# Token mix of an adaLN attention + channel-mix block: computed from the PSUM bank instead of from two SBUF copies

**Trace summary.** How to read it: one execution, slowest core, us unless ns; L and a number is a source line. 1 busy time by engine, 2 the same in 40 slices (tenths; PEclk the granted TensorE clock), 3 DMA queues, 4 the chain that set the end, 5 groups by cost and what they waited for, 6 DMA issues and landing times.

```text
span 128.5 us, 2320 instructions
## 1 busy us (share of the span) xinstructions
PE 113.9 (89%) x718; PEld 92.0 (72%) x718; DVE 99.8 (78%) x328; ACT 83.6 (65%) x166; POOL 57.4 (45%) x121
## 2 busy tenths in 40 slices
PE   5899899989999999499977999499977999999980
PEld 4647659867888788469756788469756788696860
DVE  5868725984998599949998599949995499499791
ACT  3354797369786974779547974779547928643560
POOL 4522044704670865439280865439380357035330
PEclk9999999999999999999999999999999999999999
DMA  3750795000000020000200020000200200002005
GB/s 97 219 135 3 268 298 136 0 0 0 0 3 0 5 82 3 0 3 11 76 0 0 0 82 0 0 5 7 75 0 3 82 8 0 0 0 82 0 5 163
DMA packets 9964, 5.93 MB, mean 46 GB/s; under 512 B 848, under 2 KB 9696, under 8 KB 9952
## 3 DMA queue, kind: packets, MB, share of 16 engines
q1 hardware_dynamic: 9936, 5.78, 15.6%
q10 hardware_dynamic: 16, 0.00, 0.0%
HBM read 3.68 MB, written 2.11 MB: 45 GB/s over the span
## 4 chain that ended last, share of the span: by engine, by line
PE 54%; DVE 33%; issue 6%; POOL 2%; DMA 2%; ACT 1%; DVEq 0%; POOLq 0%
PE pv L747 17%; DVE scores L552 9%; PE scores L727 7%; DVE xrT L491 6%; PE bank_c L618 6%; PE bank_a L738 5%; DVE xs L590 5%; DVE st L448 4%; PE pv L616 4%; PE bank_c L616 3%; PE scores L692 2%; PE scores L698 2%; PE scores L697 2%; POOL rstd L244 2%; DMA xs<-in_L_attn_x_dram 2%
## 5 line engine op out<-in xcount | busy, mean ns | idle before, releaser
L317 ACT ACTIVATE xn<-xs,sh,rstd 128x128 f32<-128x128 f32 x56 | 23.9, 497 | 13.3 <-POOL sh L255 13.3
L747 PEld LDWEIGHTS pv<-ftok,pT 128*128 128x128 f32 x256 | 29.8, 191 | 3.3 <-issue 3.3
L747 PE MATMUL pv<-ftok,pT 128*128 128x129 f32 x256 | 29.9, 274 | 0.0
L552 DVE CUSTOM_DVE_ANT_0 scores<-scores,bias 128x512 f32<-128x512 f32 x32 | 21.3, 717 | 1.0 <-PE scores L698 0.7
L250 POOL TENSOR_SCALAR ve<-mv 128x2 f32<-128x2 f32 (+1 forms) x21 | 4.1, 193 | 38.7 <-DVE mv L454 38.2
L332 ACT ACTIVATE pT<-scores 128x512 f32<-128x512 f32 x32 | 17.0, 592 | 2.8 <-PE scores L727 2.8
L253 POOL TENSOR_TENSOR rstd<-ve,neg_half 128x2 f32<-128x2 f32 (+1 forms) x21 | 16.9, 806 | 1.8
L448 DVE BATCH_NORM_STATS2 st<-xs 128x6 f32<-128x128 f32 x64 | 14.8, 282 | 1.5 <-DMA xs<-in_L_attn_x_dram 0.9
L692 PE MATMUL scores<-fT_hi 128*128 128x512 f32 x32 | 15.3, 479 | 0.0
L485 DVE TENSOR_TENSOR dT<-h2T 128x512 f32<-128x512 f32 (+1 forms) x9 | 5.7, 633 | 11.6 <-ACT h2T L323 11.5
L305 POOL TENSOR_TENSOR fT_lo<-fT,fT_hi 128x512 fp32r<-128x512 f32 x7 | 9.7, 1390 | 7.1 <-ACT fT_hi L328 7.1
(11 more groups left out here) (103 smaller groups left out, 213.3 us busy)
## 6 DMA issues: line engine op xcount, KB each, us to landing
xs<-in_L_attn_x_dram SPq DMA_DIRECT2D x7, 256.0 KB, 5.8
out_dram<-ys SPq DMA_DIRECT2D x7, 256.0 KB, 2.3
gates<-gate_dram SPq DMA_DIRECT2D x1, 896.0 KB, 4.9
xs<-in_L_attn_x_dram SPq DMA_DIRECT2D x2, 128.0 KB, 2.2
wm<-in_L_wmod_dram SPq DMA_DIRECT2D x1, 256.0 KB, 3.2
out_dram<-ys SPq DMA_DIRECT2D x2, 128.0 KB, 2.2
wm<-in_L_wmod_dram SPq DMA_DIRECT2D x1, 128.0 KB, 2.3
wa<-in_L_attn_W_dram SPq DMA_DIRECT2D x1, 64.0 KB, 2.7
```

The costliest lines, as they stand in the source:

```text
L317: ins = act.activation(dst[:, j], xs[:, b, j], ACT.Identity, scale=rs[:, j:j + 1], bias=sh[:, j:j + 1])
L552: dve.tensor_tensor_reduce(E[i][:], E[i][:], bias[:, (NT - 1 - i) * P:(NT - 1 - i) * P + S], 1.0, LOWEST, ALU.add, ALU.max, mx[:, i:i + 1] ...
L747: mm = pe.matmul(O[h][:, j * (D + 1):(j + 1) * (D + 1)], pT[:, k, blk(2 * h + j)], ftok[:, k], start=(k == 0 and j == 0), stop=(k == NT - ...
```

**Old kernel.**

| what | value |
| --- | --- |
| time, median of 3 runs | 131.18 us (130.48 to 134.66) |
| span of the profiled execution | 128.5 us |
| granted TensorE clock, mean | 1.000 |
| PE, DVE, ACT, POOL busy | 113.9, 99.8, 83.6, 57.4 us |
| start of the score shift matmuls (L727) on the chain of waits, t = 1 to 7 | 28.08, 40.91, 55.40, 69.90, 84.39, 98.88, 110.96 us |
| last step: h2T by ScalarE / the four exps / first PV matmul | 111.31 to 112.07 / 111.97 to 113.97 / 113.08 us |
| tail: h2T of the second half starts / its xkT ends | 120.77 / 122.55 us |

**Reference program.**

```python
h = layernorm(x) * (1 + ca) + sa
x = x + ga * attention(h)            # f = h@W + b; softmax(f f^T + bias) f
h = layernorm(x) * (1 + cb) + sb     # x is now normalised again: xn2
h_prev = concat([0, h[:, :-1]])      # the token before
xr = mu_r * h + (1 - mu_r) * h_prev  # the token mix
xk = mu_k * h + (1 - mu_k) * h_prev
x = x + gb * sigmoid(xr @ W_r.T) * (square(relu(xk @ W_k.T)) @ W_v.T)
```

**Modification.**

`h2T` and `dT` are gone. Seven small GpSimd operations make per-feature columns once: `now = mu*(1+cb)`, `before = (1-mu)*(1+cb)`, and column 0 of `u` as `mu*sb`. For each batch ScalarE reads the bank of transposes twice and writes `u = before*bank + sb` for k and for r, shifted by one token, into a buffer of the batch's own. VectorE forms `xkT = now*bank + u` and `xrT` likewise, with the bank (PSUM) as its first operand. In steps 1 to 6 ScalarE's part moves from between the second and third exp to behind the fourth; in step 7 it stays ahead of the exps. `k` waits for `xrT` too, since the mix now reads the bank that `k` overwrites.

```diff
+            def mix_columns():
+                pool.wait_ge(w_in, 80)
+                pool.wait_ge(dve_mod, 2)
+                pool.tensor_scalar(one_less[:], vecs[:, 1:3], -1.0, 1.0, ALU.mult, ALU.add).then_inc(pool_one_less, 1)
+                for n, mu in ((0, mu_k_col), (1, mu_r_col)):
+                    pool.tensor_scalar(now[:, n], modT[:, :, 3], mu, 1.0, ALU.mult, ALU.mult).then_inc(pool_mix, 1)
+                    pool.tensor_scalar(u[:, :, n, 0], modT[:, :, 2], mu, 1.0, ALU.mult, ALU.mult).then_inc(pool_mix, 1)
+                pool.wait_ge(pool_one_less, 1)
+                for n in range(2):
+                    pool.tensor_scalar(before[:, n], modT[:, :, 3], one_less[:, 1 - n:2 - n], 1.0, ALU.mult,
+                                       ALU.mult).then_inc(pool_mix, 1)
 ...
-            def scaled_h2T(b):
-                act.wait_ge(pe_h2T, b + 1)
-                at_least(act, dve_xr, b)
-                modulate(h2T[:, 1:S + 1], h2T_bank(b)[:], b, 2, act_h2T)
+            def previous_token(b, cols, src, n):
+                act.wait_ge(pe_h2T, n + 1)
+                for m in range(2):
+                    act.activation(u[:, b, m, cols.start + 1:cols.stop + 1], src, ACT.Identity,
+                                   scale=before[:, m, b:b + 1], bias=modT[:, b, 2:3]).then_inc(act_u, 1)
 ...
                 if t == LAST:
                     tanh(t - 2, slice(0, S), r_bank(t - 2)[:])
-                    scaled_h2T(t - 1)
+                    previous_token(t - 1, slice(0, S), h2T_bank(t - 1)[:], t - 1)
 ...
                     exp(t, 0)
                     exp(t, 1)
-                if is_mixed(t - 1) and t < LAST:
-                    scaled_h2T(t - 1)
                 if 0 <= t:
                     exp(t, 2)
                     exp(t, 3)
+                if is_mixed(t - 1) and t < LAST:
+                    if t == 1:
+                        act.wait_ge(pool_mix, 6)
+                    previous_token(t - 1, slice(0, S), h2T_bank(t - 1)[:], t - 1)
 ...
-            def mixed_tokens(n, cols, prev):
-                dve.wait_ge(act_h2T, n + 1)
-                at_least(dve, dve_xr, n)
-                nxt = slice(prev.start + 1, prev.stop + 1)
-                dve.tensor_tensor(dT[:, cols], h2T[:, nxt], h2T[:, prev], ALU.subtract).then_inc(dve_d, 1)
-                dve.wait_ge(dve_d, n + 1)
+            def mixed_tokens(n, b, cols, src):
+                if n == 0:
+                    dve.wait_ge(pool_mix, 6)
+                dve.wait_ge(act_u, 2 * (n + 1))
                 at_least(dve, pe_k, min(n, LAST))
-                dve.scalar_tensor_tensor(xkT[:, cols], dT[:, cols], mu_k_col, h2T[:, prev], ALU.mult,
+                dve.scalar_tensor_tensor(xkT[:, cols], src, now[:, 0, b:b + 1], u[:, b, 0, cols], ALU.mult,
                                          ALU.add).then_inc(dve_xk, 1)
                 at_least(dve, pe_r, min(n, LAST))
-                dve.scalar_tensor_tensor(xrT[:, cols], dT[:, cols], mu_r_col, h2T[:, prev], ALU.mult,
+                dve.scalar_tensor_tensor(xrT[:, cols], src, now[:, 1, b:b + 1], u[:, b, 1, cols], ALU.mult,
                                          ALU.add).then_inc(dve_xr, 1)
 ...
             def k_of(b):
                 pe.wait_ge(dve_xk, b + 1)
-                pe.wait_ge(act_h2T, b + 1)
+                pe.wait_ge(dve_xr, b + 1)
 ...
                     for h in range(2):
+                        if t == LAST and h == 1:
+                            pe.wait_ge(dve_xr, LAST)
```

More of the change, by code:

```diff
@@ L108, in adaln_attention_channelmix_kernel @@
         xn2 = sb("xn2", [P, NT, D])
-        h2T = sb("h2T", [P, S + 1])
-        dT = sb("dT", [P, S])
+        one_less = sb("one_less", [P, 2])
+        now = sb("now", [P, 2, B])
+        before = sb("before", [P, 2, B])
+        u = sb("u", [P, B, 2, S + 1])
         xkT = sb("xkT", [P, S])
@@ L149, in adaln_attention_channelmix_kernel @@
             sem(n) for n in ("dve_st2", "dve_mv2", "dve_last_xn2", "pool_ve2", "pool_rstd2", "pool_sh2"))
-        act_xn2, pe_h2T, act_h2T, dve_d, dve_xk, dve_xr = (
-            sem(n) for n in ("act_xn2", "pe_h2T", "act_h2T", "dve_d", "dve_xk", "dve_xr"))
+        act_xn2, pe_h2T, act_u, dve_xk, dve_xr, pool_one_less, pool_mix = (
+            sem(n) for n in ("act_xn2", "pe_h2T", "act_u", "dve_xk", "dve_xr", "pool_one_less", "pool_mix"))
         pe_k, act_relu, act_ka, pool_wv, pe_r, act_tanh, pe_v, dve_gv, pool_y, dve_y, stored = (
@@ L285, in add_mix @@
                                    ALU.add).then_inc(pool_y, 1)
-            pool.wait_ge(dve_const, 2)
+            pool.wait_ge(dve_const, 1)
             rstd1_of(0)
             for t in STEPS:
+                if t == 0:
+                    mix_columns()
                 if is_mixed(t - 2):
@@ L421, in _ @@
                         normalize(xn2, t, blocks(h), rstd2, sh2, act_xn2)
-            act.wait_ge(dve_xr, LAST)
             for h in range(2):
@@ L426, in _ @@
                     tanh(LAST - 1, slice(0, S), r_bank(LAST - 1)[:])
-                act.wait_ge(pe_h2T, LAST + h + 1)
-                modulate(h2T[:, 1 + h * H:1 + (h + 1) * H], E[h][:, 0:H], LAST, 2, act_h2T)
+                previous_token(LAST, half(h), E[h][:, 0:H], LAST + h)
             for h in range(2):
@@ L436, in _ @@
             dve.memset(neg_half[:], -0.5).then_inc(dve_const, 1)
-            dve.memset(h2T[:, 0:1], 0.0).then_inc(dve_const, 1)
             dve.memset(ones_r[:].bitcast(F32), 1.0).then_inc(dve_const, 1)
@@ L572, in _ @@
                 if t == LAST:
-                    mixed_tokens(t - 1, slice(0, S), slice(0, S))
+                    mixed_tokens(t - 1, t - 1, slice(0, S), h2T_bank(t - 1)[:])
                 if is_mixed(t - 2) and t + 2 >= B:
@@ L596, in _ @@
             normalize(xn2, LAST, 1, mv2, rstd2, pool_rstd2, 2 * LAST + 1, dve_last_xn2)
-            mixed_tokens(LAST, half(0), half(0))
-            mixed_tokens(LAST + 1, half(1), half(1))
+            for h in range(2):
+                mixed_tokens(LAST + h, LAST, half(h), E[h][:, 0:H])
             gated_v(LAST - 1, slice(0, S), v_bank(LAST - 1)[:])
@@ L764, in last_r @@
                 pe.wait_ge(dve_xr, LAST + h + 1)
-                pe.wait_ge(act_h2T, LAST + h + 1)
                 each_block(blocks(h), lambda j: E[h][:, blk(j % 2)], lambda j: xrT[:, blk(j)], wrT, pe_r)
```

**Forecast.** It took the chain of waits through VectorE, where the mix ends late, to bound steps 2 to 5. Terms: 131.2 - 5.2 (steps 2 to 5) + 0.6 (step 7) - 0.35 (tail) = 126.2 us, range 125.0 to 128.5.

**Outcome.** The edit saved 3.6% of the run time.

The changed kernel takes 126.85 us (median of 4 runs, 126.03 to 128.50) against 131.17 us before. The ratio is 0.9637, 95% interval 0.9567 to 0.9707: faster by 3.6%. The forecast was 126.2 us, range 125.0 to 128.5. The profiled execution is the one of 128.50 us: some executions of either kernel run for a stretch at a lower TensorE clock, take over 1.5% longer than the fastest, and are left out of the ratio.

The account below looks back on a forecast made before the run.

Parts of the forecast that it names:

- step 7: Last step: the extra ScalarE pass ahead of the exps, which already pace the attention matmuls, loses 0.6 us.
- steps 2 to 5: Four middle steps: each falls from 14.49 to about 13.2 us, 4 x 1.3 = 5.2 us gained.
- VectorE's mix, and not TensorE, sets steps 2 to 5: Attention output is ready at 74.27 us, but VectorE reads it only after xrT ends at 76.67.
- the mix would start about 4.0 us into the step: Two ScalarE passes end near 73.9 us; two VectorE operations then end near 75.35, 1.3 us earlier than 76.67.
- SBUF access shared with GpSimd: Fused operations take 1.79 and 1.76 us beside ys and fT_lo, against 0.75 in step 1, both inputs in SBUF.
- an input in PSUM frees them: VectorE operations with one PSUM input run fast beside GpSimd, about 0.7 us each.
- the score pass: Evidence for the new operations' time: with one input in PSUM it averages 717 ns over all 32, also beside GpSimd.
- the new operations take 0.7 us: The two fused VectorE operations of the mix, reading PSUM and u, take about 0.7 us each.
- the prediction's strongest way to a slower time: PSUM-and-u operations still slow to 1.76 us; mix ends near 77.4, time about 134.5 us; slower by over 2% 0.06.
- The end: Tail of the kernel: dT goes and a ScalarE pass comes, about 0.35 us gained.
- Steps 1 and 6: No loss was counted for either; step 1 was said to be set by TensorE at 12.83 us.

**Why the prediction was right.**

The main cause of the measured gain of 3.6% is that the two fused operations of the token mix no longer wait for GpSimd. These two form xkT and xrT, and on VectorE they stand ahead of the readout of the attention output; the mix is this part of the step, with dT before the change. In steps 2 to 5 the two took 1.79 and 1.76 us beside the ys add and the fT_lo subtraction, and 0.75 and 0.74 us after the change. The mix ends 5.36 instead of 6.77 us after the start of the step, and the step falls by the same 1.41 us, from 14.49 to 13.08. That the stall was the cost, and not the number of passes, was shown on the kernel before: with nothing but the ys add moved to the end of GpSimd's step, all three passes kept, xkT and xrT took 0.75 us each and the step fell to 12.89 us.

Point by point:

- That VectorE's mix, and not TensorE, sets steps 2 to 5: right. TensorE is busy for 12.84 us of a step of 14.50. After the change the mix still sets the step, 0.26 us above what TensorE is busy.
- That the mix would start about 4.0 us into the step (at 73.9 us on the time axis of before) and end 1.3 us earlier than before: right, 3.95 and 1.41 us.
- That the fused operations were slow through SBUF access shared with GpSimd: right. With both inputs in SBUF and ys beside them they took 1.86 and 1.75 us, and without ys beside them 0.75.
- That an input in PSUM frees them: right as a rule, and the score pass (717 ns on average before; 0.70 us beside ys, once ys was moved there) was good evidence for it. With ys forced to run beside the mix and the operand in PSUM, xkT took 0.75 us and the step 13.08; with the operand in SBUF instead, 1.86 and 15.22. The Trainium skill, page "SBUF — State Buffer", section "Who interferes with whom", says that a VectorE instruction with at most one SBUF input does not contend with GpSimd outside the two-port modes, while one with two contends with a GpSimd instruction that reads SBUF. By that rule the trace agrees, with 0.75 against 1.86 us.
- That the PSUM operand is what makes the new operations take 0.7 us in this kernel: wrong, and here the forecast was lucky, since they would have been nearly as short without it, 0.83 and 0.74 us. The prediction placed the start of the mix near 74.0 us and knew that ys runs from 73.17 to 74.44, but it did not ask whether the two still overlap. They hardly do. With the PSUM operand replaced by one in SBUF (such a kernel leaves out the current token's share) and nothing else touched, the changed kernel kept a step of 13.18 us. The extra ScalarE pass and its place behind the four exps, which looked like a price, moved the mix out of GpSimd's way: 1.31 of the 1.41 us were gained without the PSUM operand. With the PSUM operand and ys forced back beside the mix the whole 1.41 were there too, so either cure was enough.
- That the operations might still slow down beside GpSimd with an input in PSUM, and that each of four steps would then take 0.75 us longer than before (the prediction's strongest way to a slower time): they did not slow down, and such a stall would not have come about by losing the PSUM operand alone, for the same reason. It took a further wait on GpSimd, which makes ys start with the mix, to bring the stall back, and then the step was 0.73 us longer than before (15.22 against 14.49). The size was right, the condition was not.
- Sizes: steps 2 to 5 gave 5.65 us, forecast 5.2. Step 7, with the second pass ahead of the exps, lost 0.36, forecast 0.6. The end gained 0.25, forecast 0.35. Steps 1 and 6 were taken as free, and lost 0.39 and 0.34: there nothing had stalled, so the later start of the mix only put it past the attention output, and VectorE became what the step waits for. The terms sum to -4.81 us by the traces, the forecast was -4.95, and the medians differ by 4.32. That the sum came this near is in part luck: 0.73 us of loss that it did not count in steps 1 and 6, and 0.10 less at the end, met 0.45 us more gain in steps 2 to 5 and 0.24 less loss in step 7.

The removed dT pass (0.69 us) is not where the gain lies: the kernel before with only ys moved kept it and had the shorter step. The second ScalarE pass and the move behind the fourth exp delay the start of the mix by 1.39 us (3.95 against 2.56 us into the step). The mix then ends 5.36 us into the step, against 4.71 where only ys was moved (74.50 - 69.79).

**What to carry to other kernels.**

When VectorE operations of one line and shape show two durations, look at what GpSimd runs beside the long ones before cutting passes: here the stall was worth 1.6 us per step, and the shortest step, 12.89 us, still had every pass. There are two cures, one input in PSUM or a place in time where GpSimd's operation does not run beside them, and either was enough. Moving GpSimd's add was the smaller edit and gave the shorter step, 12.89 against 13.08 us. When a change does both, as a delay that looks like a cost can do, test them apart before naming one as the cause.

**What the runs showed of the hardware that was not expected.**

The stall goes both ways and depends on which comes first. xrT with two SBUF inputs (in the changed kernel with its PSUM operand replaced), begun 0.45 us before fT_lo, kept its 0.74 us, and fT_lo took 1.42 instead of 1.27. Where ys ran first, the wait fell on VectorE: 1.04 us (1.79 - 0.75) beside a GpSimd operation of 1.27, in the kernel before. The Trainium skill, page "SBUF — State Buffer", section "SBUF: two separate sides", says that whichever of two such instructions starts first gets the shared ports for the whole instruction and the other fully blocks. The trace agrees for xrT and fT_lo in who waits, and nearly in how long: fT_lo ends 1.13 us after xrT (77.10 and 75.97 us), where it takes 1.27 alone.

The waits are regular enough to reckon with. In steps 2 to 5 of these kernels, wherever xkT or xrT waited, it ended 0.54 or 0.55 us after GpSimd's: xkT at 74.98 after ys at 74.44 in the kernel before, at 75.31 after 74.76 with the PSUM operand replaced, at 93.26 after 92.71 with ys also beside the mix; and xrT after fT_lo, 76.67 and 76.12, 94.93 and 94.38. Taking 0.75 us alone, the operation runs as if from 0.20 us ahead of GpSimd's recorded end, which is why 0.28 us of overlap cost xkT only 0.08. Whether the ports come free early or the record runs long is not shown.

With almost equal starts the records do not show the order: with ys beside the mix and both inputs in SBUF, xkT is recorded 0.04 us before ys (91.40 and 91.44 us), and it was xkT that waited, 1.86 us in all.
